# First two attention steps of a sequence moved into the preceding tail; both probability evictions of 16 score steps on ScalarE

**Profile.** How to read it: one execution, slowest core, us unless ns; L and a number is a source line. 1 busy time by engine, 2 the same in 40 slices (tenths; PEclk the granted TensorE clock), 3 DMA queues, 4 the chain that set the end, 5 groups by cost and what they waited for, 6 DMA issues and landing times.

```text
span 3929.1 us, 79077 instructions
## 1 busy us (share of the span) xinstructions
PE 3401.4 (87%) x29449; PEld 2281.7 (58%) x29449; DVE 2842.7 (72%) x6189; ACT 1990.4 (51%) x4561; POOL 985.5 (25%) x1246
## 2 busy tenths in 40 slices
PE   3989889898888989889898988989889898988976
PEld 1556566566556656566565556656566565556654
DVE  5667776777777777776777777777776777777654
ACT  1545455464555546455464555546455464555522
POOL 4050410505023050411505023050411505023010
PEclk8999999999999999999999999999999999999976
DMA  2000000000000000000000000000000000000000
GB/s 66 1 28 2 23 10 15 18 2 28 4 23 10 6 26 2 23 10 15 17 2 28 4 23 9 7 25 2 23 10 15 17 2 28 4 23 7 7 19 3
DMA packets 53318, 57.34 MB, mean 15 GB/s; under 512 B 8848, under 2 KB 35280, under 8 KB 52944
## 3 DMA queue, kind: packets, MB, share of 16 engines
q1 hardware_dynamic: 52944, 52.30, 4.4%
HBM read 47.56 MB, written 4.72 MB: 13 GB/s over the span
## 4 chain that ended last, share of the span: by engine, by line
PE 51%; DVE 30%; issue 10%; ACT 6%; POOL 2%; DVEq 0%; DMA 0%; POOLq 0%; ACTq 0%
PE PS L1030 9%; PE PS L1055 8%; PE PS L1037 8%; DVE NMX L788 4%; PE PS L1192 3%; PE PS L1166 3%; PE PS L1115 3%; DVE WATT L895 2%; ACT ATT L572 2%; PE PS L1080 2%; PE PS L1177 2%; DVE ATT L811 2%; DVE MX L892 2%; DVE ATT L813 2%; PE PS L1230 2%
## 5 line engine op out<-in xcount | busy, mean ns | idle before, releaser
L572 ACT ACTIVATE ATT<-PS,NMX 128x512 f32<-128x512 f32 x1024 | 694.0, 683 | 549.8 <-DVE NMX L788 545.2
L788 DVE TENSOR_REDUCE NMX<-PS 128x1 f32<-128x512 f32 x1024 | 653.0, 679 | 326.4 <-PE PS L1030 325.2
L1037 PEld LDWEIGHTS PS<-ID,ATT 128*128 128x128 f32 x4096 | 449.4, 144 | 495.9 <-issue 444.8
L1037 PE MATMUL PS<-ID,ATT 128*128 128x128 f32 x4096 | 588.0, 285 | 88.8 <-ACT CXT L557 54.4
L1030 PE MATMUL PS<-QKT 64*128 64x512 f32 x2048 | 589.7, 654 | 84.8 <-ACT ATT L572 78.8
L499 POOL COPY GSIL<-REC 128x512 f32<-128x512 f32 x128 | 78.5, 613 | 2122.2 <-DVE REC L785 2122.2
L1055 PE MATMUL PS<-ATT,VE 128*64 128x128 f32 x8192 | 557.8, 278 | 7.5 <-DVE CXT L780 7.5
L1055 PEld LDWEIGHTS PS<-ATT,VE 128*64 128x64 f32 x8192 | 441.9, 138 | 60.7 <-issue 57.1
L648 ACT ACTIVATE WATT<-WATT 128x512 f32<-128x512 f32 x256 | 161.5, 631 | 450.4 <-DVE WATT L895 325.4
L796 DVE COPY ATT<-PS 128x512 f32<-128x512 f32 x512 | 349.3, 682 | 36.6 <-PE PS L1037 35.1
L580 ACT ACTIVATE ATT<-PS 128x512 f32<-128x512 f32 x512 | 303.8, 594 | 0.0
(11 more groups left out here) (190 smaller groups left out, 5680.7 us busy)
## 6 DMA issues: line engine op xcount, KB each, us to landing
X<-in_x SPq DMA_DIRECT2D x32, 256.0 KB, 2.9
X<-weights SPq DMA_DIRECT2D x64, 128.0 KB, 2.9
XN<-weights SPq DMA_DIRECT2D x64, 128.0 KB, 2.9
GSIL<-weights SPq DMA_DIRECT2D x64, 128.0 KB, 2.9
R<-weights SPq DMA_DIRECT2D x64, 128.0 KB, 2.9
out<-X1B SPq DMA_DIRECT2D x16, 256.0 KB, 2.4
WQKV<-in_wqkv SPq DMA_DIRECT2D x1, 768.0 KB, 4.4
WG<-in_wg_t SPq DMA_DIRECT2D x1, 576.0 KB, 5.7
```

What stands on the lines that cost most here:

```text
L572: act.activation(PR[:, u % NP, :], PS[:, plan.bank("scores", u), :], ACT.Exp, bias=NMX[:, u:u + 1], accum_out=SUM[:, u:u + 1]).then_inc(s. ...
L788: dv.tensor_reduce(NMX[:, u:u + 1], PS[:, plan.bank("scores", u), :], AX.X, ALU.max, negate=True).then_inc(s.neg_max, 1)
L1037: last = pe.transpose(PS[:, bank, k * P:(k + 1) * P], PR[:, v % NP, k * P:(k + 1) * P], ID[:, :])
```

**Old kernel.**

| what | value |
|---|---|
| median of three runs | 3929.61 us (3928.52 to 3932.21) |
| the profiled execution: its time, its span | 3931.28 us, 3929.1 us |
| mean granted TensorE clock | 0.962 |
| busy: TensorE | 3401.4 us, 87% |
| busy: VectorE | 2842.7 us, 72% |
| busy: ScalarE | 1990.4 us, 51% |
| busy: GpSimd | 985.5 us, 25% |

**Reference program.**

```python
x = L0_attn_inputs                                  # (16, 512, 128)
xn = layernorm(x)
s = L0_attn(xn)       # 16 query heads, 4 key/value heads of 64: q, k RMS-normed, rotary, full softmax, Wo
g = silu(L0_ffn(xn))  # sigmoid router (2 of 4 groups, 4 of 16 experts), 16 experts + a shared one
x = x + s * g
xn = layernorm(x)
s = L1_attn(xn)       # windowed attention (64 wide, blended), projection, residual, GELU MLP
g = silu(L1_ffn(xn))  # gate, up and down product on blockwise FP4-rounded operands
x = x + s * g
```

```python
scores = einsum('bhqd,bhkd->bhqk', q, k)            # k and v repeated over 4 query heads
attn = softmax(scores.astype(float32), axis=-1)
out = einsum('bhqk,bhkd->bhqd', attn, v)
```

**Change tried.** Steps 0 and 1 of the next sequence's layer 0 run behind the tail slots 49 and 51 of the pass before it, with one more layer-1 stage at each of their halves, and that sequence's own pass begins at step 2. The order in which banks are claimed follows this. In the score steps in which layer 1 runs its 16 window pairs, both evictions of transposed probabilities go to ScalarE; elsewhere they alternate as before. The diff also has a third part: a projection's PSUM bank is released by a new semaphore after the second of the two products that read it, no longer after the addition that follows them.

```diff
@@ -63,7 +63,7 @@
...
 def evac_on_act(u):
-    return u % 2 == 0
+    return u % 2 == 0 or 0 <= u // 2 + LAG_T - (len(EARLY) + LEAD // 2) < PAIRS
@@ -79,6 +79,7 @@
...
 LAG_T, LAG_O = 1, 2
+LEAD = 10
 PU = 2 * NT
@@ -95,6 +96,7 @@
...
 ROUTE = (8, 14, 16, 22, 24)
+EARLY = {FIRST + 16: 0, FIRST + 18: 1}
 SLOTS_A = FIRST + KV * NT + 5
@@ -127,25 +129,28 @@
-        for n in range(SLOTS_A):
...
+    def claim(self, n):
+        uses = self.uses
...
@@ -156,10 +161,15 @@
...
     uses, some = [], lambda b: b if 0 <= b < B else None
-    return [Plan(i, past, uses, some(i - 1), some(i), some(i - 2)) for i in range(B + 2)]
-LEAD = 10
+    passes = [Plan(i, past, uses, some(i - 1), some(i), some(i - 2)) for i in range(B + 2)]
+    for i, plan in enumerate(passes):
+        for n in range(len(EARLY) if plan.main else 0, SLOTS_A):
+            plan.claim(n)
+            if n in EARLY and plan.ahead:
+                passes[i + 1].claim(EARLY[n])
+    return passes
@@ -392,25 +402,43 @@
...
-        def both(layer0, layer1):
...
-            n = 0
-            while layer0 is not None or layer1 is not None:
-                if n < STEPS and layer1 is not None and next(layer1, OVER) == OVER:
-                    layer1 = None
-                if layer0 is not None:
-                    said = next(layer0, OVER)
-                    if said == OVER:
-                        layer0 = None
-                if layer1 is not None and n < STEPS and next(layer1, OVER) == OVER:
-                    layer1 = None
-                if layer0 is not None and said == MID:
-                    next(layer0)
-                if layer1 is not None and n >= STEPS and next(layer1, OVER) == OVER:
-                    layer1 = None
-                n += 1
+        def program(layer0, layer1):
...
+            def halves(part):
+                said = next(part, OVER)
+                yield said
+                if said == MID:
+                    next(part)
+            def moved(part):
+                return None if part is None or next(part, OVER) == OVER else part
+            heads = [layer0(plan) if plan.main or plan.ahead else None for plan in passes]
+            for i, plan in enumerate(passes):
+                head, tail = heads[i], layer1(plan) if plan.second else None
+                n = len(EARLY) if plan.main else 0
+                while head is not None or tail is not None:
+                    step = halves(head) if head is not None else iter(())
+                    if n < STEPS:
+                        tail = moved(tail)
+                        head = None if next(step, OVER) == OVER else head
+                        tail = moved(tail)
+                        next(step, None)
+                    else:
+                        head = None if next(step, OVER) == OVER else head
+                        next(step, None)
+                        tail = moved(tail)
+                    if n in EARLY and plan.ahead:
+                        step = halves(heads[i + 1])
+                        tail = moved(tail)
+                        next(step)
+                        tail = moved(tail)
+                        next(step, None)
+                    n += 1
@@ -810,9 +836,12 @@
...
                                              COS[:, t, :, :], ALU.mult))
-                            ch.link(dv.tensor_tensor(T2.rearrange("p h (c d) -> p h c d", c=2),
+                            dv.tensor_tensor(T2.rearrange("p h (c d) -> p h c d", c=2),
                                              ps.rearrange("p (h c d) -> p h c d", c=2, d=DH // 2)[:, :, ::-1, :],
-                                             SIN[:, t, :, :].rearrange("p h (c d) -> p h c d", c=2), ALU.mult))
+                                             SIN[:, t, :, :].rearrange("p h (c d) -> p h c d", c=2), ALU.mult)\
+                                .then_inc(s.rope_read, 1)
+                            ch.wait()
+                            dv.wait_ge(s.rope_read, past.rope_read + p + 1)
                             dv.tensor_tensor(T1[:, p % 4, 0:GH, :], T1[:, p % 4, 0:GH, :], T2, ALU.add)\
@@ -976,7 +1004,7 @@
...
                     elif kind == "proj":
-                        pe.wait_ge(s.rope_parts, past.rope_parts + i + 1)
+                        pe.wait_ge(s.rope_read, past.rope_read + i + 1)
                     elif kind == "gate":
@@ -543,8 +571,7 @@
...
-                for plan in passes:
-                    both(layer0(plan) if plan.main or plan.ahead else None, layer1(plan) if plan.second else None)
+                program(layer0, layer1)
```

More of the change, by code:

```diff
@@ L30 @@
 NW = 8
-PAIRS = NW * QUAD // 2
 FF = 4 * HID
@@ L37 @@
 UNITS = H * NT
+PAIRS = NW * QUAD // 2
 GU = REP * NT
@@ L106 @@
 AHEAD = dict(x_loaded=16, ln_var=1, ln_rstd=1, ln_done=1, xt_psum=1, xt_ready=1, xnt_ready=1, logit_psum=1, logit_exp=1,
-             proj_psum=KV * NT, v_ready=KV * NT, sumsq=KV * NT, rope_parts=KV * NT, rstd_qk=KV * NT // 2,
+             proj_psum=KV * NT, v_ready=KV * NT, sumsq=KV * NT, rope_read=KV * NT, rope_parts=KV * NT, rstd_qk=KV * NT // 2,
              qn_ready=KV * NT, turned_psum=KV * NT, turned_copied=KV * NT)
@@ L129, in __init__ @@
         self.uses = uses
-        for n in range(SLOTS_A):
[L131 to L148, removed]
+    def claim(self, n):
+        uses = self.uses
+        if self.main and n in SUMS:
+            uses.append((self.index, "sums", SUMS[n]))
+        if self.ahead and n == XTURN:
+            uses.append((self.index, "xn", 0))
+        if self.main and n < STEPS:
+            uses += [(self.index, "scores", 2 * n), (self.index, "scores", 2 * n + 1)]
+        if self.main and 0 <= n - LAG_T < STEPS:
+            uses += [(self.index, "probs", 2 * (n - LAG_T)), (self.index, "probs", 2 * (n - LAG_T) + 1)]
+        if self.main and n == WEIGHTS:
+            uses.append((self.index, "weights", 0))
+        if n in self.turn:
+            uses.append((self.index, "turned", self.turn[n]))
+        if n in self.proj:
+            uses.append((self.index, "proj", self.proj[n]))
+        if self.main and n in MOE:
+            uses += [(self.index, "gate", MOE[n]), (self.index, "up", MOE[n])]
+        if self.ahead and n == LOGIT:
+            uses.append((self.index, "logits", 0))
     def bank(self, kind, i):
@@ L256, in build @@
             ln_var ln_rstd ln_done xt_psum xt_ready xnt_ready logit_psum logit_exp
-            proj_psum v_ready sumsq rope_parts rstd_qk qn_ready
+            proj_psum v_ready sumsq rope_read rope_parts rstd_qk qn_ready
             turned_psum turned_copied
```

**Estimate beforehand.** TensorE was taken as the busiest engine, its idle time and slow stretches as what could be won. Net gains of 5 to 6 us per pass over 15 to 16 passes gave about 85 us, so 3845 us, 8 in 10 between 3790 and 3900.

**After the run.** The kernel needs nearly the same time, 0.19% less.

| | kernel before | changed kernel |
|---|---|---|
| median time, 20 runs each | 3930.23 us (3928.22 to 3932.45) | 3923.10 us (3915.07 to 3929.22) |
| ratio, 95% interval | | 0.9981 (0.9974 to 0.9988) |
| span of the profiled execution | 3929.1 us | 3924.1 us |
| mean granted TensorE clock | 0.962 | 0.957 |

The change makes the kernel 0.2% faster, 7 us where 85 were forecast. The middle of the run is equally long in both kernels: a pass took 235.49 us before and takes 235.53 us now, as a mean of the same ten passes. The few microseconds come from the ends: until layer 0 has ended for the first sequence the changed kernel takes 2.4 us longer, and after it has ended for the fifteenth 7.7 us less.

The account below looks back on a forecast made before the run.

Parts of the forecast that it names:

- The seam between two passes: Start of a pass: steps 0 and 1 done in the tail fill TensorE's waits; 3 us idle, 1 to 2 us clock.
- The idle part: Start of a pass: TensorE's waits of 2.23 and 3.48 us mostly filled by steps 2 and 3; about 3 us.
- The clock part: First 19 us of a pass, at a granted clock of 0.82: 1 to 2 us to be won.
- The copies moved to ScalarE: Score steps beside the windowed attention: sixteen copies leave VectorE; 2 us expected of 5.8 us idle TensorE time.
- The rival that two copies in a row would delay ScalarE's exponentials: Score steps: exponentials delayed while VectorE sets the tail's length; 1.5 us per pass net, 3955 us; chance of slower 0.08.
- The earlier release of the projection's bank: Projections: bank given back before the rotary add, TensorE waiting 5.4 us per pass for it; about 2 us come back.
- The cost in the tail: Tail: about 3 us more work each for TensorE and VectorE, four second-layer stages slip in; a loss of 3 us.
- The sum: Whole kernel: 5 to 6 us per pass, times 15 to 16 passes, about 85 us faster.

**Why the prediction was wrong.**

**The main cause.** The change takes idle time from TensorE, and TensorE's clock takes the same time back. Per pass, as means of ten passes in the middle of the profiled executions, idle time fell by 2.33 us (26.12 to 23.79), while the time lost at half clock, which is half of TensorE's busy time at that level, rose by 2.30 us (4.22 to 6.52). The pass stayed at 235.5 us and the kernel at 0.9981 of its time. In the lengths of the stretches it shows too: the score steps beside layer 1's window pairs took 96.3 us where half clock fell into them and 93.1 where it did not, and the end of the tail took 39.5 us against 37.2 in a variant with full clock there, together 3.9 us per pass in the mean. That the clock is a cause and not a companion is shown by the changed kernel with 20 unread transposes (2.35 us) put into TensorE's 3.3 us wait in the tail: VectorE's result came as late as before and TensorE had more to do, but the half-clock time fell from 13.7 to 4.1 us per pass and the kernel took 3880.2 us instead of 3923.1. Even so it is 50 us below the kernel before, and not the 85 forecast: the forecast of idle time was too large as well (about 4 us per pass, where 2.3 were measured).

**The seam between two passes.** Running two score steps of the next sequence in the tail was to give 3 us of idle time and 1 to 2 us of clock per pass. The idle part was nearly right: at the start of a pass it went from 5.75 to 3.12 us. The clock part is the step that failed: in place of a gain of 1 to 2 us, the whole pass lost 2.30 us to the clock. The slow clock did leave the start (6.8 us of half clock, now none), but I booked this as a gain without asking where TensorE would next wait. It came back as 3.4 us in the score steps beside layer 1's window pairs, 1.7 in those behind them and 5.1 in the end of the tail, as means per pass (the 3.4 us in the stretch with the expert gates stayed). The 1.7 us cost no time, as waits became shorter by as much. In the steps beside the window pairs TensorE is busy 94% of the time, so each microsecond at half clock costs half a microsecond of the kernel; at the start of a pass a part of it (1.8 of 6.8 us) had fallen on waits.

**The copies moved to ScalarE** were to give 2 us per pass. The mechanism was right, the size too large: the idle time in those steps falls by 1.1 to 1.2 us. With the evictions alternating again and all else as changed, the kernel took 3949.6 us, so they are worth 24 us; 17 to 19 of these are that idle time, and the rest was not traced. The rival that two copies in a row would delay ScalarE's exponentials did not come true; ScalarE was busy 65.4 of 93.1 us there.

**The earlier release of the projection's bank** was to give 2 us per pass; this step has the wrong sign. I counted TensorE's 87 us of waiting for the rotary addition as time to be had. It waited 76 us for the product ahead of the addition instead, and the stretch with the expert gates became only 0.5 us shorter. With the release put back behind the addition, the kernel took 3895.1 us, 28 us less than the changed one, with 4.4 us of half clock per pass instead of 13.7. In the two traces the stretches with the same clock are equally long but for the gates, so it is the clock that the early release costs here. Without the early steps it did not help either: in that kernel, which keeps the early release and the moved copies, the stretch with the expert gates took 38.1 us against 36.5 before, with 1.0 us more idle time. Why a shift of half a microsecond in one stretch decides whether a wait in another is followed by a slow one was not settled.

**The cost in the tail** was put at 3 us per pass. In the end of the tail it was 5.5 us of idle time (0.68 to 6.18), as the wait for the rounded hidden tile of layer 1 grew from 0.7 to 3.3 us; but the score steps before the tail and the gates got 5.3 us back (14.45 us of idle time in the three stretches, now 14.69). When the four layer-1 stages that had slipped into the tail were put into the score steps 26 to 29 instead, that wait fell to 1.3 us, but the kernel took 3985.3 us, as a wait of 4.8 us opened there. So that place for them is worse than the tail.

**The sum.** The forecast of 85 us added up 5 to 6 us per pass, of which about 4 were idle time and 1 to 2 clock. The runs showed 2.3 us of idle time and a loss of 2.3 us to the clock. With the bank released late the rest of the change gives 36 us (0.9907), but that is not the forecast come true: of its 2.7 us per pass, 2.1 are clock and 1.1 idle time, with 0.6 us more work. (The forecast also took a pass for 239 us; it is 235.5. The sum does not hang on it.)

**What to carry to other kernels.**

Where TensorE is the busiest engine, a gain has to be counted in three terms: work at full clock, what the slow clock costs, and idle time. Filling one wait while opening another can end at zero, as it did here, so look for the new wait before adding up the filled ones. If the granted clock is below 1 in a stretch where TensorE sets the pace, look at the wait ahead of it. Cheap work that nobody reads, put into that wait, gave 43 us here, more than the whole change; in the stretch with the expert gates, where filling the wait shortened the stretch by only 0.2 us, the same remedy gave nothing clear of noise.

**What the runs showed of the hardware.**

- The records of the granted clock hold two values here, 1 and 0.5. The Trainium skill, "TensorE: Matmul & The Clock Gate", What's actually happening, has the same two levels, 2.4 and 1.2 GHz, set by how busy TensorE has been of late. The matrix work agrees: twelve 128x128 transposes took 1.53 us at one level and 2.82 us at the other, where the clock fell during the wait ahead of them.
- What follows a wait is not fixed by its length. In the changed kernel with the evictions alternating again, TensorE's wait of 3.29 us for the hidden tile comes in 14 passes. In three of them the transposes behind it ran at full clock and took 1.53 us; in the others half clock covered some or all of them, and they took up to 2.82 us:

```profile
1442.95 2.82 PE L1283 MATMUL PS<-ID,FH 128*128 128x128 f32 x12 [3.29 <-DVEq L976]
1678.53 1.53 PE L1283 MATMUL PS<-ID,FH 128*128 128x128 f32 x12 [3.29 <-DVEq L976]
```

- The same holds for a shorter wait. One of 1.6 us for a copy in the score steps was followed by 6.8 us of half clock in every second pass of the changed kernel and by none in the passes between. The pattern repeats: in the profiled execution the passes from the third to the one before last took 233.4 and 237.7 us in turn.

```profile
1727.15 0.63 PE L1065 MATMUL PS<-ID,ATT 128*128 128x128 f32 x4 [1.64 <-ACT CXT L584]
1728.63 1.07 PE L1083 MATMUL PS<-ATT,VE 128*64 128x128 f32 x16
1960.50 0.63 PE L1065 MATMUL PS<-ID,ATT 128*128 128x128 f32 x4 [1.62 <-ACT CXT L584]
1962.00 1.96 PE L1083 MATMUL PS<-ATT,VE 128*64 128x128 f32 x16
```

- The rotary addition, VectorE on SBUF alone, 128x320, took 585 ns in the mean in the changed kernel with the projection's bank released late, 620 before, 650 in the changed one and 678 without early steps, while the two products beside it (480 ns), which read PSUM, did not change. These means mix two kinds. In the changed kernel 137 of the 256 additions took 494 ns in the mean and 119 took 829 ns; GpSimd was working on tiles of 64 or more columns beside each of the 119 and beside 26 of the 137. So a long addition goes with GpSimd's work; that GpSimd's work is the cause was not shown by a run that changed it.
